# Embedding, norms and projections of a batch moved from a stage of their own into the attention of the batch before

**Profile.** One profiled execution on the slowest core, in us unless ns is written; L12 is line 12 of the kernel. 1 busy time (PEld: TensorE's weight loads), 2 busy tenths in 40 slices (PEclk: granted clock), 3 DMA queues, 4 the chain that ended last, 5 costly groups with the idle time before them and its releaser, 6 DMA issues. The chain is left out here.

```text
span 4497.8 us, 95970 instructions
## 1 busy us (share of the span) xinstructions
PE 3988.8 (89%) x32578; PEld 2283.2 (51%) x32579; DVE 2794.7 (62%) x5042; ACT 1994.7 (44%) x3485; POOL 804.9 (18%) x832
## 2 busy tenths in 40 slices
PE   5749999999999999999999999999999999750598
PEld 3425554555455545554555455545554555440497
DVE  6746666666666666666666666666666666680244
ACT  1314444445444445444444444545544554320354
POOL 1211111111111111111111111111111111117444
PEclk8759999999999999999999999999999999865799
DMA  3530000000000000000000000010001001265321
GB/s 115 167 112 26 24 22 27 23 22 21 28 21 22 21 28 21 21 21 28 21 22 21 28 21 22 21 28 21 22 21 28 21 21 29 94 221 161 99 83 52
DMA packets 140176, 205.44 MB, mean 46 GB/s; under 512 B 34240, under 2 KB 100127, under 8 KB 138636
## 3 DMA queue, kind: packets, MB, share of 16 engines
q1 hardware_dynamic: 129884, 171.70, 13.1%
q0 software_dynamic: 9808, 27.37, 1.7%
HBM read 128.96 MB, written 85.95 MB: 48 GB/s over the span
## 5 line engine op out<-in xcount | busy, mean ns | idle before, releaser
L787 ACT ACTIVATE pt<-score 128x512 f32<-128x512 f32 x2304 | 1371.8, 597 | 1520.0 <-PE score L564 1488.3
L564 PE MATMUL score<-xh,kt 128*128 128x512 f16 (+9 forms) x7552 | 1818.4, 297 | 65.7 <-DMA xh<-nmh 35.9
L843 DVE TENSOR_REDUCE part_max<-pre 128x1 f32<-128x512 f32 x2340 | 1538.7, 688 | 428.4 <-PE pre L627 341.6
L564 PE MATMUL score<-xl,kt 128*128 128x512 f16 (+9 forms) x3776 | 1108.1, 296 | 0.0
L564 PEld LDWEIGHTS score<-xh,kt 128*128 128x128 f16 x7552 | 714.6, 97 | 602.9 <-ACT pt L787 119.8
L627 PE MATMUL pre<-kt,xh 126*128 126x512 f16 (+10 forms) x4355 | 875.6, 284 | 6.8 <-DVE part_max L843 5.6
L880 POOL TENSOR_TENSOR dgl<-dt,dgh 128x387 f16<-128x387 f32 x260 | 239.8, 922 | 2051.7 <-ACT dgh L770 2051.7
L574 PE MATMUL o_bank<-pt,vo 128*32 128x512 f32 x4608 | 606.5, 609 | 0.0
L627 PEld LDWEIGHTS pre<-kt,xh 126*128 126x128 f16 (+1 forms) x4355 | 375.2, 106 | 455.3 <-DVE part_max L843 265.6
L564 PEld LDWEIGHTS score<-xl,kt 128*128 128x128 f16 x3776 | 369.7, 98 | 218.6 <-issue 27.1
L820 DVE SCALAR_TENSOR_TENSOR ta<-shared,rb,rot 128x512 f32<-128x512 f32 x195 | 146.4, 751 | 457.4 <-PE shared L584 437.9
(11 more groups left out here) (196 smaller groups left out, 4019.0 us busy)
## 6 DMA issues: line engine op xcount, KB each, us to landing
kt<-k_parts SPq DMA_DIRECT2D x195, 96.0 KB, 3.0
routed_rows<-in_blank SPq DMA_DIRECT2D x64, 225.8 KB, 3.1
ex_rows<-routed_rows SPq DMA_DIRECT2D x56, 258.0 KB, 2.8
vo<-v_rows SPq DMA_DIRECT2D x65, 192.0 KB, 2.4
v_rows<-vals SPq DMA_DIRECT2D x8, 1536.0 KB
q<-q_parts SPq DMA_DIRECT2D x66, 96.0 KB, 2.0
xh<-q_parts SPq DMA_DIRECT2D x130, 48.0 KB, 2.9
xl<-q_parts SPq DMA_DIRECT2D x130, 48.0 KB, 2.5
```

Source lines behind the costliest of these rows:

```text
L564: ins = pe.matmul(out[:, x - lo:y - lo], w, r, start=(i == 0), stop=(i == len(passes) - 1))
L787: act.activation(pt[:, (4 * ((GROUPS * p + n // TC) % 2)) + n % TC, :], score[n % 3][:, :], ACT.Exp).then_inc(s_exp, 1)
L843: dve.tensor_reduce(part_max[:, n:n + 1], pre[PLACE[n] % 2][:, :], AX.X, ALU.max).then_inc(s_max, 1)
```

**Old kernel.**

| | us |
|---|---|
| median of 3 runs | 4494.72 |
| lowest and highest | 4490.64, 4496.7 |
| profiled execution, its own time | 4499.49 |
| its span in the profile | 4497.8 |

**Computes.**

```python
h = einsum('bsf,fd->bsd', x, Wtok) + pe          # image tokens
h = concatenate([h, txt], axis=1)                # (8, 1536, 128)

def attention(inputs):                           # called with layernorm(h)
    x = layernorm(inputs) * gamma + beta
    q, k, v = x @ Wq.T + bq, x @ Wk.T + bk, x @ Wv.T + bv      # 8 heads of 16
    content = einsum('bshd,bthd->bhst', q + u_bias, k)
    pos_score = rel_shift(einsum('bshd,thd->bhst', q + v_bias, pos_emb @ Wpos.T))
    attn = softmax((content + pos_score) / sqrt(128))
    return (attn @ v) @ Wo.T + bo

h = h + attention(layernorm(h))
h = h + routed_ffn(layernorm(h))                 # 8 experts, untouched by the change
```

**Modification.** The embedding stage now treats batch 0 alone. The other seven batches are treated inside the attention of the batch before, in chunks of 512 tokens, three chunks per batch. Chunk k stands in units 2k (load of the tokens; for image tokens transposes `EX` and embedding product `EE`) and 2k+1 (two norms `LA` to `LE`, transposes `EZ`, products `EQ`, `EK`, `EW`, stores). Units 6 and 7 of a batch, unit 4 apart from the load and the store of the text, and all of the last batch have none. The work that ScalarE and GpSimd did in the embedding stage goes to VectorE, with the exception of the inverse root, which is now a power on GpSimd followed by a correction step on VectorE. The query scale is put into the weights.

The order of the pieces inside a unit (`PLAN`) is changed, the buffer of exponentials has three groups instead of two, the scratch buffers `ta`, `tb`, `af` and `dt` have two slots instead of three or four, eight units are unrolled in the loop body instead of four, and the last batch is written out behind the loop. Its last unit prepares nothing more.

```diff
 PLAN = {
-    0: "R0", 3: "R1", 4: "PV0 R2", 7: "M0 M1", 8: "PRE PRE PV1", 9: "PRE X0 PRE", 11: "PRE M2 PRE", 12: "PRE",
-    13: "X1 PRE", 14: "PRE XC0", 15: "PV2 EV0 PRE PRE XC1 X2 PRE", 16: "PRE PV3", 17: "PRE PRE X3", 18: "PRE PRE",
-    20: "PRE PRE PV4 PRE", 21: "XC2 PRE", 22: "PRE", 24: "PRE PRE PV5 PRE", 25: "PRE", 26: "PRE EV1", 27: "PRE",
-    28: "PRE", 29: "PRE XC3 PRE PV6 PRE PRE", 31: "PRE PRE", 32: "PRE NM0", 34: "GUARD0", 35: "PV7 PV8 EV2",
+    0: "R0", 2: "R1", 5: "M0", 6: "PRE", 7: "R2 PRE", 9: "PRE X0",
+    11: "PRE PRE M1 M2 PRE PRE PV0 PV1 PV2 XC0 PRE PRE X1 PRE", 13: "XC1 PRE", 15: "PRE PRE X2", 16: "PRE PRE EV0",
+    18: "PRE", 19: "PRE", 20: "PRE", 21: "PRE XC2", 22: "PRE", 23: "PRE X3 PRE PRE XC3 PV3 PV4 PV5 PRE", 24: "PRE",
+    25: "PRE", 26: "PRE", 27: "EV1 PRE", 28: "PRE", 29: "PRE", 30: "PRE PRE", 31: "PRE", 32: "PRE PRE",
+    33: "PRE NM0", 35: "GUARD0 PV6 PV7 PV8 EV2",
 }
+PLAN_IMAGE = {17: "EX0", 18: "EE0"}
+PLAN_PARTS = {1: "LA0 LB0", 3: "LC0 LD0", 4: "LE0", 6: "LA1 LB1", 7: "LC1", 8: "LD1", 9: "LE1",
+              13: "EZ0", 17: "EQ0", 19: "EK0", 21: "EW0"}
+UNIT_PLANS = (PLAN_IMAGE, PLAN_PARTS, PLAN_IMAGE, PLAN_PARTS, {}, PLAN_PARTS, {}, {})
...
 # embed_block, all_turns
-            turn(-1, 1, None, 2, False)
-            with eng.Fori(0, B // 2 - 1) as i:
-                for p in range(2):
-                    turn(2 * i + p, p, i, 2, True)
-            turn(B - 2, 0, B // 2 - 1, 1, True)
-            turn(B - 1, 1, B // 2 - 1, 0, True)
+            turn(-1, 1, None, 1, False)
+            turn(0, 0, 0, 0, True)
...
 # attend_block
-        ta, tb, af = sb("ta", [P, NC, CH]), sb("tb", [P, NC, CH]), sb("af", [P, NC, CH])
-        dt = sb("dt", [P, 4, 3 * DW])
-        pt = sb("pt", [P, 8, CH])
+        ta, tb, af = sb("ta", [P, 2, CH]), sb("tb", [P, 2, CH]), sb("af", [P, 2, CH])
+        dt = sb("dt", [P, 2, 3 * DW])
+        pt = sb("pt", [P, TURNS * TC, CH])
...
-            with eng.Fori(0, B) as b:
-                with eng.Fori(0, NH // HEADS) as hp:
-                    for n in range(HEADS):
...
+            with eng.Fori(0, B - 1) as b:
+                for n in range(NH):
+                    unit(b, n, AHEAD, True, 2)
+                batch_end(b, b * SHARED_B + FIRST.size + SHARED_B - NC)
+            plans = [BARE] * (NH - 1) + [LAST]
+            for n in range(NH):
+                unit(B - 1, n, plans, False, NH - 1 - n)
...
 # TensorE
+                    elif kind == "EX":
+                        for t in range(TC):
+                            ins = pe.transpose(shared[0][0:F_IN, t * P:(t + 1) * P], x8[:, t, :], g.ident[:, :])
+                    elif kind == "EE":
+                        for t in range(TC):
+                            ins = pe.matmul(shared[1][:, t * P:(t + 1) * P], xt[:, t * P:(t + 1) * P], g.wtok[:, :],
+                                            start=True, stop=True)
+                    elif kind == "EZ":
+                        for t in range(TC):
+                            ins = pe.transpose(shared[0][:, t * P:(t + 1) * P], z[:, t, :], g.ident[:, :])
+                    elif kind in ("EQ", "EK"):
+                        pe.matmul(shared[which][:, :], g.wt[:, which, :], xnc, start=True,
+                                  stop=True).then_inc(s_shared, 1)
+                    elif kind == "EW":
+                        for t in range(TC):
+                            ins = pe.matmul(shared[0][:, t * P:(t + 1) * P], xnc[:, t * P:(t + 1) * P], g.wt[:, 2, :],
+                                            start=True, stop=True)
...
 # VectorE, one chunk
+                    if kind == "LA":      # LA and LB once for each of the two norms
+                        for t in range(TC):
+                            ins = dve.bn_stats(st[:, t, :], src[:, t, :])
+                    elif kind == "LB":
+                        for t in range(TC):
+                            ins = dve.bn_aggr(mv[:, t, :], st[:, t, :])
+                    elif kind == "LC":
+                        dve.tensor_scalar(var[:, :], mv[:, :, 1], EPS, None, ALU.add).then_inc(s_var, 1)
+                    elif kind == "LD":    # four small operations on [P, TC]
...
+                    elif kind == "LE":
+                        for t in range(TC):
+                            ins = dve.tensor_scalar(dst[:, t, :], src[:, t, :], mv[:, t, 0:1], root[:, t:t + 1],
+                                                    ALU.subtract, ALU.mult)
...
+                    elif kind in ("EQ", "EK"):
+                        dve.tensor_scalar(halves[:, which, 0, :], shared[which][:, :], bias[:, 0:1], None,
+                                          ALU.add).then_inc(s_half, 1)
+                        dve.scalar_tensor_tensor(halves[:, which, 1, :], shared[which][:, :], bias[:, 0:1],
+                                                 halves[:, which, 0, :], ALU.add, ALU.subtract).then_inc(s_sread, 1)
...
 # GpSimd
+                        if kind == "LC":
+                            pool.tensor_tensor(root[:, :], var[:, :], expo[:, :], ALU.pow).then_inc(s_pow, 1)
```

More of the change, by code:

```diff
@@ L196, in embed_block @@
     g.pick = kept("pick", [P, 2, 2, VW])
+    g.pe_tok, g.wtok, g.bvb = kept("pe_tok", [P, 8, D]), kept("wtok", [F_IN, D]), kept("bvb", [P, D])
     g.s_tables = ctx.enter_context(nc.semaphore("tables"))
@@ L281, in _ @@
                 all_turns(sp, turn)
-                for p in range(2):
-                    sp.wait_ge(s_out[p], 16 * 5 * (B // 2 + 1))
+                sp.wait_ge(s_out[0], 16 * 5 * 2)
             @block.gpsimd
@@ L469, in unit_order, with __init__ @@
         steps.append(("S", n))
-        for name in PLAN.get(n, "").split():
+        for name in (PLAN.get(n, "") + " " + extra.get(n, "")).split():
             steps.append((name, next(maxima)) if name == "PRE" else (name[:-1], int(name[-1])))
     return steps
+class UnitPlan:
+    def __init__(self, order):
+        banks = {"R": (0, 1), "X": (0, 1), "GUARD": (0,), "EX": (0,), "EE": (1,), "EZ": (0,), "EQ": (0,), "EK": (1,),
+                 "EW": (0,)}
+        self.order = order
+        uses = [(kind, n) for kind, n in order if kind in banks or kind == "M"]
+        taken = [set((n % 2,) if kind == "M" else banks[kind]) for kind, n in uses]
+        self.size = len(uses)
+        self.nth = {x: i for i, x in enumerate(uses)}
+        self.read = {x: max([j + 1 for j in range(i) if taken[i] & taken[j]], default=0) for i, x in enumerate(uses)}
 def reached(need):
@@ L486 @@
 PLACE = {m: i for i, m in enumerate(MAXIMA)}
[L487 to L492, removed]
+BARE = UnitPlan(unit_order({}))
+FIRST = UnitPlan([(kind, n) for kind, n in BARE.order if kind not in ("S", "PV", "EV")])
+LAST = UnitPlan([(kind, n) for kind, n in BARE.order if kind in ("S", "PV", "EV")])
+AHEAD = [UnitPlan(unit_order(extra)) for extra in UNIT_PLANS]
 NEEDS_A = reached(lambda m: min(NC - 1, (m // NC + 1) * P // CH))
 NEEDS_DG = reached(lambda m: m // NC // 3 if m % NC == m // NC // TC else -1)
-SHARED = len(USES)
-SHARED_B = SHARED * NH + NC
+SHARED_B = sum(plan.size for plan in AHEAD) + NC
 LINKS_PREP = 2 * 4
 LOADS = 8
+TURNS = 3
+LINKS_LN = 2 * 3
+PARTS = 5
 def attend_block(nc, ctx, io, g):
@@ L530, in attend_block @@
         o_bank = bank("o_bank")
-        s_clear, s_ahead = sem("cleared"), sem("unit_ahead")
+        s_clear = sem("cleared")
+        s_ex, s_hc, s_hst, s_ln, s_z1, s_z2, s_halves, s_vals, s_parts = (
+            sem(n) for n in ("tokens_in", "tokens_embedded", "tokens_stored", "norm_chain", "normed", "normed_twice",
+                             "halves", "values", "parts_stored"))
+        s_root, s_half, s_var, s_pow, s_expo = (
+            sem(n) for n in ("root", "half", "variance", "power", "exponent"))
+        s_begun = sem("store_begun")
         s_load = [sem("loaded0"), sem("loaded1")]
@@ L631, in turns, with unit @@
         def turns(eng, body, batch_end):
-            with eng.Fori(0, B) as b:
-                with eng.Fori(0, NH // HEADS) as hp:
-                    for n in range(HEADS):
[L635 to L640, removed]
+            def unit(b, n, plans, ahead, after):
+                u, use = b * NH + n, b * SHARED_B + FIRST.size + sum(plan.size for plan in plans[:n])
+                body(b=b, n=n, p=n % 2, u=u, q=1 - n % 2, v=u + 1, loads=b * (NH // 2) + (n + 1) // 2 + 1, use=use,
+                     links=(u + 1) * LINKS_PREP, plan=plans[n], c=b * NC + n // 2, ahead=ahead, after=after)
+            with eng.Fori(0, B - 1) as b:
[5 more added lines that the diff above has]
+                unit(B - 1, n, plans, False, NH - 1 - n)
+            batch_end(B - 1, (B - 1) * SHARED_B + FIRST.size + sum(plan.size for plan in plans))
         with nc.Block() as block:
@@ L692, in _, with tokens @@
-                turns(sp, body, lambda b: sp.wait_ge(s_ahead, 48))
-                sp.wait_ge(s_turn, 48 * (UNITS + 2))
-                sp.wait_ge(s_guard, 32 * (UNITS + 1))
```

(100 more changed lines are left out.)

206 lines of the change are left out of this document (130 added, 76 removed).

**Forecast.** The attention was taken as bound by TensorE, busy 3424.3 of 3522 us, with VectorE work free if its answers come in time. The sum -174.5 - 25 + 90 + 20 = -90 us gave 4405 us, between 4362 and 4448.

**Effect.** The edit hardly moved the run time (-0.21%).

The changed kernel takes 4489.09 us (median of twelve executions; 4479.4 to 4497.24) against 4495.71 us for the kernel before (twelve as well), a ratio of 0.9979 with a 95% interval of 0.9971 to 0.9987. It is faster by 0.2%, 6.6 us, where 90 us were forecast; 4489 lies above the forecast range, which ended at 4448. The profiled execution has a span of 4489.2 us.

What follows compares the result with a forecast made beforehand.

Steps and rivals of the forecast that it cites:

- The embedding stage gives 174.5 us: Embedding stage before the attention: seven batches fall away at 24.9 us each, 174.5 us, all on the path.
- The last unit prepares nothing, 25 us: Last unit of the attention: it prepares nothing more, which saves 25 us of TensorE.
- The products moved in cost TensorE 90 us: TensorE in the attention: seven batches' work, 119.7 us at a clock of 0.75, adds 90 us at full clock.
- VectorE's added work costs 1 us in each of 21 units, 20 us in all: Attention units: fuller VectorE gives maxima later to two banks TensorE waits for, 1 us per unit, 20 us in all.
- The prediction's own warning: Attention: new order and fuller VectorE make TensorE wait 2 us more in 64 units, about 4530 us; slower had 0.07.
- The new order, the larger loop and the smaller buffers were taken as neutral: Attention units: the new order of pieces was taken as neutral; loop and buffers had no term in the sum.
- only 0.4 us of a unit is idle: TensorE inside an attention unit: some 0.4 us idle, the reason given for taking the new order as neutral.

**Why the prediction was wrong.**

The main cause first. Moving seven batches' embedding into the attention should have brought 90 us and brought 6.6, since the 42 norms that were moved along cost about 155 us there instead of the 20 us that were put down for all new waits. With the norms left out and every product and store kept, the kernel took 4335.0 us (one execution) against 4489.1.

- **"The embedding stage gives 174.5 us": right, and a little more.** The first exponential of the attention came at 154.9 us instead of 340.4, 185.5 us earlier.
- **"The last unit prepares nothing, 25 us": somewhat too much.** The last unit brought 19.2 us (50.0 to 30.8). The whole last batch went from 426.0 to 399.4 us; that this comes near the 25 is chance, since the other 7.4 us came from the new order and the loop body.
- **"The products moved in cost TensorE 90 us": right, 83 us were measured.** Without the norms the 21 units that hold them took 1160.9 us, 71 us above 21 bare units of 51.9 us (a bare unit holds nothing of the moved work), and the units with the embedding product cost some 12 us. Scaling the old stage's busy time by its clock (119.7 us at 0.75) was a good price.
- **"VectorE's added work costs 1 us in each of 21 units, 20 us in all": this step failed.** It cost 7.2 us a unit: the units 1, 3, 5 of a batch, which hold norms and products, averaged 62.5 us in the changed kernel and 55.3 us without the norms. VectorE's load was forecast well (about 47 us in such a unit, 45.6 measured), but the prediction took maxima that come late as the only effect. The trace shows another: the norms were put after score steps 1 to 9, and there VectorE is a link of the chain that prepares the next unit (turned queries, their low halves, the first diagonal, the first maxima), with TensorE waiting for each link. The low half of the mapped queries stood behind a root from GpSimd (2.29 us of waiting) and a scaling of 1.11 us. TensorE was idle for 116.1 us in these 21 units, 15.0 without the norms: 4.8 us a unit.
- **The prediction's own warning had the right mechanism at the wrong place.** It named a fuller VectorE and the new order that make TensorE wait 2 us more in each of 64 units. The bare units became shorter, and the 21 units with norms lost 7.2 us each.
- **The clock was left out of the sum; it is the small part.** After the gaps in the head TensorE ran for 3.4 us at a granted clock of 0.50, the 1.2 GHz level, in 19 of the 21 units. The other two had the same gaps and the full clock: they took 61.8 us, the nineteen 62.6 us, which makes 0.8 us a unit, 15 us in all. (With the three slots of the batch end given back, the split was 17 to 4 units, at 62.3 and 61.8 us.) The Trainium skill, "TensorE: Matmul & The Clock Gate", section "Part 1: The HAM clock gate", says that the clock is gated by how busy the array has been recently; the rows agree, with 1.00 in the bare units, which have no such gaps. The two units at 61.8 us show that the same gaps do not always bring the clock down. When the wait for GpSimd alone was taken away (one execution, 4426.7 us), the idle time of the 21 units fell to 73.2 us and none of them ran at half clock any more: 68 us came back, 43 of them idle time. Of the 151 us that the norms cost in these units 101 are idle time of TensorE. The other 50 are longer busy time, in part from the clock; what makes the rest of it is not separated.
- **Dear products are not the cause.** With three quarters of the columns of the products gone the idle time stayed (123.3 us) and only 31 us came back. With all the work kept and the norms placed after steps 20 to 31 of the unit before, the kernel took 4403.4 us, 86 us less, and the units with products 55.3 us. That this lies beside the forecast of 4405 us is chance: the late norms still cost 68 us (4403.4 against 4335.0 without them), about 3 us in each of 21 units, and not 20, and the terms of the next point, which the sum did not have, made up for it.
- **The new order, the larger loop and the smaller buffers were taken as neutral; together they brought 36 us.** Seven batches without norms took 47 us more than in the kernel before (3149.4 against 3102.3), where the products alone cost 71 + 12 = 83. One part went the wrong way: the sums of the batch end had lost two of their three slots, so ScalarE waited 4.14 us, twice in a batch end, until VectorE had divided; with the slots given back the kernel took 4463.8 us, 25 us less. Against it, a bare unit fell from 52.6 to 51.9 us, and the stop at the end of the inner loop, 2.9 us once in a batch, 20 us in seven, went away with the loop of eight units. That bare unit had looked full, 52.3 of 52.7 us busy, and still became shorter with the same products; so "only 0.4 us of a unit is idle" did not bound what an order can bring. The Trainium skill, "Trainium Kernel Development and Optimization", section "Performance Expectations", calls matmul busy time a bad measure of how near a kernel is to its limit, since matmuls are pipelined; these rows agree. The value products, now in groups of three, fell from 150.5 us of busy time in 16 units of the kernel before to 135.0 us; that this is what made the unit shorter is argued, not tried. Their row of the kernel before:

```profile
L574 PE MATMUL o_bank<-pt,vo 128*32 128x512 f32 x1140 | 150.5, 610 | 0.0
```

The forecast was -90 us and the two profiled spans differ by -8.6. Of the 81 us between them, the norms make +138 (157.5 measured in seven batches, 20 forecast). The earlier start makes -11, the products -7, the order with the loop and the buffers -36, and the rest -3.

**What to carry to other kernels.**

An engine with a third of its time free is not free at every place: before putting work into its stream, look at which of its operations another engine waits for in the steps around, and how long the inserted piece holds the stream, its own waits for a third engine included. Count what the clock takes after gaps on TensorE as a term of its own, here 15 us beside 101 us of idle time, and treat shares of busy time as a bound only for the work, never for the waits. When a change needs memory, follow each buffer that was made smaller to the place where its second user now waits: it can be far from the change, as the batch end was here.

**What the runs showed of the hardware.**

- Short waits in a busy stage can cost clock as well: behind waits of 1.89, 1.12, 1.27 and 0.81 us in the head of a unit the granted clock was 0.50 for 3.4 us in 19 of 21 such units and 1.00 in two, which were 0.8 us shorter (61.8 against 62.6 us). With waits of 0.53, 1.12 and 0.81 us in the same head, when GpSimd's root was left out, all 21 ran at 1.00.
- A power on GpSimd over a tile of 128 x 4 took 1.02 us, and VectorE, which needed it, stood idle for 2.29 us in the first norm, 1.27 us of them behind GpSimd's addition of the turned queries that was in front of it.
- The end of an inner loop that is run twice per batch cost 2.9 us once in each batch: units 3 and 4 together took 108.1 us in the kernel before, against 105.2 us for two bare units of 52.6 us. TensorE was idle for about as long before the first product of unit 4, with nothing to wait for in the trace:

```profile
1884.59 0.23 PE L564 MATMUL score<-xh,kt 128*128 128x127 f16 x1 [3.00 <-issue]
```

It is put down to issue; what it is was not tried. In the changed kernel, with eight units in the loop body, unit 3 has no such stretch.
